# The last layer by seven block products over halves of the batch, with the activations as the stationary operand

**Trace summary.** One profiled execution on the slowest core, in us unless ns is written; L12 is line 12 of the kernel. 1 busy time (PEld: TensorE's weight loads), 2 busy tenths in 40 slices (PEclk: granted clock), 3 DMA queues, 4 the chain that ended last, 5 costly groups with the idle time before them and its releaser, 6 DMA issues.

```text
span 506.9 us, 5942 instructions
## 1 busy us (share of the span) xinstructions
PE 493.9 (97%) x2134; PEld 401.5 (79%) x2134; DVE 370.6 (73%) x379; ACT 223.8 (44%) x265; POOL 74.0 (15%) x107
## 2 busy tenths in 40 slices
PE   8889999999999999999999999999999999999995
PEld 3667788887888888878888888888888888888884
DVE  4799989657789546485686769675787788886654
ACT  1255466646456635253544635432322263433430
POOL 6000001112000063995250000000000000000000
PEclk9899999999999999999999999999999999999998
DMA  8999207998521799797896225843233296223323
GB/s 158 225 224 212 56 27 174 272 234 163 139 73 41 192 224 210 114 149 111 185 230 166 84 83 129 191 114 108 83 105 103 84 212 162 83 91 117 114 54 83
DMA packets 73645, 70.69 MB, mean 139 GB/s; under 512 B 10592, under 2 KB 49552, under 8 KB 73616
## 3 DMA queue, kind: packets, MB, share of 16 engines
q1 hardware_dynamic: 65184, 57.17, 47.4%
q0 software_dynamic: 7680, 12.61, 14.9%
q10 hardware_dynamic: 752, 0.53, 0.5%
HBM read 68.19 MB, written 2.10 MB: 139 GB/s over the span
## 4 chain that ended last, share of the span: by engine, by line
PE 77%; DVE 7%; DMA 7%; SPq 5%; issue 2%; POOL 1%; ACT 1%; ACTq 0%
PE acc L983 77%; DMA tiles<-in_L_rec_Wa 3%; DMA tiles<-in_L_rec_Wn 3%; SPq L287 2%; SPq L255 2%; DVE w_lo L689 2%; DVE x_lo L694 1%; DVE tiles L744 1%; DVE tiles L651 1%; POOL tiles L418 1%; SPq L125 1%; DVE tiles L961 1%; DVE tiles L957 1%; DVE w_lo L686 1%; DVE tiles L740 0%
## 5 line engine op out<-in xcount | busy, mean ns | idle before, releaser
L983 PE MATMUL acc<-x_hi,w_hi 128*128 128x512 f32 x704 | 274.9, 392 | 5.7 <-DVE x_lo L694 3.5
L983 PE MATMUL acc<-x_lo,w_hi 128*128 128x512 f32 x704 | 274.1, 389 | 0.0
L983 PE MATMUL acc<-x_hi,w_lo 128*128 128x512 f32 x704 | 273.9, 389 | 0.0
L983 PEld LDWEIGHTS acc<-x_hi,w_hi 128*128 128x128 f32 x704 | 132.9, 189 | 37.1 <-issue 9.4
L983 PEld LDWEIGHTS acc<-x_hi,w_lo 128*128 128x128 f32 x704 | 132.3, 188 | 27.5
L983 PEld LDWEIGHTS acc<-x_lo,w_hi 128*128 128x128 f32 x704 | 132.3, 188 | 27.3
L545 ACT CAST w_hi<-w_raw 128x1024 fp32r<-128x1024 f32 x39 | 40.9, 1048 | 112.2 <-PE acc L983 108.8
L689 DVE TENSOR_TENSOR w_lo<-w_raw,w_hi 128x1024 fp32r<-128x1024 f32 x39 | 47.7, 1222 | 55.9 <-ACT w_hi L545 55.9
L694 DVE TENSOR_TENSOR x_lo<-tiles,x_hi 128x1024 fp32r<-128x1024 f32 x68 | 82.9, 1219 | 0.2 <-issue 0.2
L551 ACT CAST x_hi<-tiles 128x1024 fp32r<-128x1024 f32 (+1 forms) x68 | 71.3, 1049 | 8.6 <-DVE tiles L651 4.9
L543 ACT CAST w_hi<-w_raw 128x512 fp32r<-128x512 f32 x48 | 27.4, 619 | 68.1 <-PE acc L983 62.2
(11 more groups left out here) (68 smaller groups left out, 176.9 us busy)
## 6 DMA issues: line engine op xcount, KB each, us to landing
tiles<-in_r_field_vectors SPq DMA_DIRECT2D x48, 256.0 KB, 7.7
w_raw<-in_L_rec_Wo SPq DMA_DIRECT2D x64, 128.0 KB, 2.7
w_raw<-in_L_rec_Wa SPq DMA_DIRECT2D x60, 128.0 KB, 2.8
landing<-in_r_field_vectors SPq DMA_DIRECT2D x24, 256.0 KB, 5.7
w_raw<-in_L_rec_Wa POOLq DMA_DIRECT2D x48, 128.0 KB, 8.0
w_raw<-in_L_rec_Wa SPq DMA_DIRECT2D x8, 512.0 KB, 3.8
w_raw<-in_L_rec_Wo SPq DMA_DIRECT2D x8, 512.0 KB, 3.8
tiles<-in_L_rec_Wn SPq DMA_DIRECT2D x24, 128.0 KB, 6.7
```

The costliest lines, as they stand in the source:

```text
L983: return nc.tensor.matmul(banks[:, b, :], w[:, b * P:(b + 1) * P], x_tile, start=start, stop=stop, skip_group_check=True)
```

**Old kernel.**

| what | value |
|---|---|
| time, median of 3 runs | 506.99 us (506.92 to 507.36) |
| the profiled execution's own time | 508.94 us |
| its span | 506.9 us |
| granted TensorE clock, mean | 0.993 |
| TensorE matmul busy | 493.9 us (97%) |
| VectorE busy | 370.6 us (73%) |
| ScalarE busy | 223.8 us (44%) |
| GpSimd busy | 74.0 us (15%) |
| moved by DMA | 70.69 MB, mean 139 GB/s |
| chain that ended last | TensorE 77%, VectorE 7%, DMA 7% |

**Computes.**

```
# x: (512, 8, 1024); every W: 1024 rows per input block, 1024 columns; all float32
t   = tanh(relu(x[:, not_idx] @ Wn1 + bn1) @ Wn2 + bn2);  iv = x with the fields not_idx set to t
and = relu(concat(iv[a], iv[b]) @ Wa1 + ba1) @ Wa2 + ba2      # two pairs (a, b)
or  = relu(concat(iv[c], iv[d]) @ Wo1 + bo1) @ Wo2 + bo2      # one pair (c, d)
out = (and.sum over its pairs + or + sum of the fields of iv in no pair) / count     # (512, 1024)
```

**Change tried.** The last layer is cut into 2 x 2 blocks of weights (output half m, input half k: Wa2 or Wo2) and 2 halves of 256 batch rows, and is computed by seven block products of four pairs each instead of eight. In a pair the activations (2 blocks x 256 batch rows) are the stationary operand and 512 weight columns are moving, so a pair is 12 matmuls and its outputs come out with batch rows on partitions. The sums of weight blocks come by accumulating DMAs issued by GpSimd; the sums of activation blocks are 16 GpSimd subtractions and additions of 128 x 512. High and low parts have rings of four pairs. Three of the finished products are kept scaled in SBUF and joined with later ones. The rest is summed partly on VectorE (27 of 36 additions), and its last block pair by ScalarE scaling and 8 GpSimd additions; it is then transposed once in 32 x 32 blocks by VectorE (four instructions), moved within SBUF by 16 DMAs, and added to the kept blocks. The output is stored by rows, without a transpose behind the last matmul.

```diff
+    rest_t = xt[:, 0:BLK, :].rearrange("p (h a) b -> p h (a b)", h=2).rearrange(
         "p h (j n) -> p h j n", n=P)
+    rest_runs = xt[:, 0:BLK, :].rearrange("p g (q n) -> p g q n", n=P)
+    rest_rows = xt[:, BLK:2 * BLK, :]
+    kept = {(m, n): xt[:, 4 * BLK + at:4 * BLK + at + 2, :] for m, n, at in ((0, 0, 0), (1, 1, 2), (0, 1, 4))}
+    kept[1, 0] = rest_rows[:, HB:HB + 2, :]
...
-        for n in range(OUT0, PAIRS):
-            half, q = divmod(n - OUT0, BLK)
-            w = wa2 if q < HB else wo2
-            fill = FILLS[n]
-            raw_free(fill)
-            sp.dma_start(raws[fill.slot], plain_src(w, 2 * (q % HB) * P, half_cols(half))
-                         ).then_inc(w_landed[fill.slot], DMA)
-            if n in (OUT0 + 2, OUT0 + 3):
-                field_half(SPARE, n - OUT0 - 2)
-        for half, first, last in ((0, 0, HB), (1, 0, HB // 2), (1, HB // 2, HB)):
-            sp.wait_ge(res_ready, half * HB + last)
-            for i in range(NQ):
-                col = half * HALF + i * P
-                sp.dma_start(
-                    out[:, col + first * Q:col + last * Q].rearrange("(j c) h -> c j h", c=Q),
-                    res[i * Q:(i + 1) * Q, half, :, first * Q:last * Q]).then_inc(stored, DMA)
-        sp.wait_ge(stored, 3 * NQ * DMA)
...
+        for step in (0, 1, 4, 5, 6):
+            for p in range(PER_STEP[3]):
...
+                load_weights(3, step, p)
+            if step == 1:
+                sp.wait_ge(rest_t_ready, HB)
+                for i in range(NQ):
+                    for q in range(NQ):
+                        sp.dma_start(rest_rows[q * Q:(q + 1) * Q, :, i * P:(i + 1) * P],
+                                     rest_runs[i * Q:(i + 1) * Q, :, q, :]).then_inc(rest_landed, DMA)
+        rows = out.rearrange("(k p) n -> p k n", p=P)
+        for n, (m, half) in enumerate(((0, 1), (1, 1), (0, 0))):
+            sp.wait_ge(res_ready, n + 1)
+            sp.dma_start(rows[:, 2 * half:2 * half + 2, half_cols(m)], kept[m, half]).then_inc(stored, DMA)
+        for t in range(2):
+            sp.wait_ge(res_ready, 4 + t)
+            for part in (slice(0, P // 2), slice(P // 2, P)):
+                sp.dma_start(rows[part, t, half_cols(1)], kept[1, 0][part, t, :]).then_inc(stored, DMA)
+        sp.wait_ge(stored, 7 * DMA)
...
+        p = HB - 1
+        to = rest[:, 2 * p:2 * p + 2, :]
+        for n in range(1, len(REST_LAST)):
+            pool.wait_ge(rest_added_last, n)
+            pool.wait_ge(rest_scaled, n)
+            nc.gpsimd.tensor_tensor(to, to, scaled, ALU.add).then_inc(rest_added_last, 1)
...
+        def add_out_columns(step, p):
+            b00, b01, b10, b11 = (out_block(k, n, p) for k in range(2) for n in range(2))
+            if step == 1:
+                pool.wait_ge(x_lo_ready, X_OUT0 + p + 1)
+                ins = nc.gpsimd.tensor_tensor(b00, b00, b01, ALU.subtract)
+            elif step == 2:
+                pool.wait_ge(x_lo_ready, X_OUT0 + 4 + p + 1)
+                pool.wait_ge(c_ready, 14 * HB)
+                ins = nc.gpsimd.tensor_tensor(b00, b00, b11, ALU.add)
+            elif step == 4:
+                pool.wait_ge(out_sums, p + 1)
+                ins = nc.gpsimd.tensor_tensor(b01, b11, b01, ALU.subtract)
+            else:
+                pool.wait_ge(x_lo_ready, X_OUT0 + 8 + p + 1)
+                ins = nc.gpsimd.tensor_tensor(b00, b00, b10, ALU.subtract)
+            ins.then_inc(out_sums, 1)
+        for p in range(4):
+            add_block(3, 1, p)
+        for p in range(4):
+            add_out_columns(1, p)
+        for p in range(4):
+            add_block(3, 2, p)
+            add_out_columns(2, p)
+        for p in range(4):
+            add_block(3, 3, p)
+            add_out_columns(4, p)
+        for p in range(4):
+            add_block(3, 4, p)
+            add_out_columns(6, p)
...
+            nc.scalar.activation(scaled, src, ACT.Copy, scale=coef[:, s:s + 1]).then_inc(rest_scaled, 1)
...
+            if n - OR0 in range(4, 12) or n == OR0 + 14:
+                scale_rest(min(n - OR0 - 4, len(REST_LAST) - 1))
...
+    scaled = hid[:, BLK + 2:BLK + 4, :]
+    def out_block(k, n, p):
+        return hid[:, k * BLK + 2 * p:k * BLK + 2 * p + 2, n * PART:(n + 1) * PART]
+    def out_columns(step, p):
+        k, n = {0: (0, 0), 1: (0, 0), 2: (0, 0), 3: (1, 1), 4: (0, 1), 5: (1, 0), 6: (0, 0)}[step]
+        return out_block(k, n, p)
+    def out_banks(step):
+        if step == 5:
+            return psum[0][:, 0:2, :]
+        return psum[1][:, 2 * (step % 2):2 * (step % 2) + 2, :]
+    def out_w(j):
+        r = j % OUT_RING
+        if r < 2:
+            return w_more[:, 2 * r:2 * r + 2, :], w_more[:, HB + 2 * r:HB + 2 * r + 2, :]
+        r -= 2
+        return whi[:, 2 * r:2 * r + 2, :], wlo[:, 2 * r:2 * r + 2, :]
+    def out_x(j):
+        r = j % OUT_RING
+        return (xhi[:, r, :].rearrange("p (u b) -> p u b", u=2),
+                xlo[:, r, :].rearrange("p (u b) -> p u b", u=2))
...
+        def out_places_free(j):
+            if j < 2:
+                act.wait_ge(x_lo_ready, X_OUT0)
+                act.wait_ge(rest_step, REST_DONE[2])
+                act.wait_ge(rest_added_last, 1)
+                act.wait_ge(pairs_done, OUT0 - 2)
+            elif j < OUT_RING:
+                act.wait_ge(pairs_done, OUT0)
+            else:
+                act.wait_ge(pairs_done, OUT0 + j - OUT_RING + 1)
+        def out_x_ready(step, p):
+            if step == 0:
                 act.wait_ge(and_added, 4)
-                act.wait_ge(w_lo_ready, OR0)
-            if n == OUT0 + HB:
+            elif step in (3, 5):
                 act.wait_ge(c_ready, 14 * HB)
-            x_hi(X_OUT0 + n - OUT0, out_columns(q))
-            if n - OUT0 in (0, 1):
-                or_hidden(n - OUT0)
+            else:
+                act.wait_ge(out_sums, (1, 2, 4, 6).index(step) * 4 + p + 1)
+        def keep_out(step):
+            act.wait_ge(pairs_done, pair_of(3, step, 3) + 1)
+            if step == 0:
+                act.wait_ge(rest_step, REST_DONE[4])
+                act.wait_ge(rest_added_last, 3)
+            m, n, scale = ((0, 0, inv), (1, 1, minus_inv), (0, 1, inv))[step]
+            nc.scalar.activation(kept[m, n], out_banks(step), ACT.Copy, scale=scale[:, 0:1]
+                                 ).then_inc(act_read, 1)
+        for step in range(STEPS):
+            for p in range(PER_STEP[3]):
+                j = 4 * step + p
+                w_ready(3, step, p)
+                out_places_free(j)
+                nc.scalar.copy(out_w(j)[0], raw_of(3, step, p)).then_inc(w_hi_ready, 1)
+                out_x_ready(step, p)
+                if step == 2:
+                    ins = nc.scalar.activation(out_x(j)[0], out_columns(step, p), ACT.Copy, scale=-1.0)
+                else:
+                    ins = nc.scalar.copy(out_x(j)[0], out_columns(step, p))
+                ins.then_inc(x_hi_ready, 1)
+                if j in (1, 3):
+                    or_hidden(j // 2)
+                elif p == 2 and step in (1, 2, 3):
+                    keep_out(step - 1)
...
+        def turn_rest(p):
+            if p == 0:
+                dve.wait_ge(rest_step, len(REST))
+                dve.wait_ge(rest_added_last, SPARE + 1)
+            half, b = divmod(2 * p, HB)
+            nc.vector.transpose(rest_t[:, half, :, b * Q:(b + 2) * Q].rearrange("p j (u r) -> p u j r", r=Q),
+                                rest[:, 2 * p:2 * p + 2, :].rearrange("p u (j c) -> p u j c", c=Q)
+                                ).then_inc(rest_t_ready, 1)
+        def add_to_kept(n):
+            m, half = ((0, 0), (1, 1), (0, 1))[n]
+            dve.wait_ge(act_read, ACT_READS_BEFORE[3] + n + 1)
+            dve.wait_ge(rest_landed, NQ * NQ * DMA)
+            at = m * HB + 2 * half
+            nc.vector.tensor_tensor(kept[m, half], kept[m, half], rest_rows[:, at:at + 2, :], ALU.add
+                                    ).then_inc(kept_added, 1)
+        def finish(step):
+            m, half, scale, added = {3: (0, 1, inv, 3), 4: (1, 1, minus_inv, 2), 5: (0, 0, inv, 1)}[step]
+            dve.wait_ge(pairs_done, pair_of(3, step, 3) + 1)
+            dve.wait_ge(kept_added, added)
+            nc.vector.scalar_tensor_tensor(kept[m, half], out_banks(step), scale[:, 0:1], kept[m, half],
+                                           ALU.mult, ALU.add).then_inc(res_ready, 1)
+        for step in range(STEPS):
+            for p in range(PER_STEP[3]):
+                j = 4 * step + p
+                n = OUT0 + j
+                w_h, w_l = out_w(j)
+                dve.wait_ge(w_hi_ready, n + 1)
+                nc.vector.tensor_tensor(w_l, raw_of(3, step, p), w_h.bitcast(F32), ALU.subtract
+                                        ).then_inc(w_lo_ready, 1)
+                x_h, x_l = out_x(j)
+                dve.wait_ge(x_hi_ready, X_OUT0 + j + 1)
+                if step == 2:
```

(185 more changed lines are left out.)

16 lines of the change are left out of this document (5 added, 11 removed).

**Effect.** The kernel now needs 6.7% more time.

The changed kernel takes 541.19 us (540.52 to 542.3), against 507.18 us (506.92 to 507.54) for the kernel before on the same chip: a ratio of 1.067, 95% interval 1.065 to 1.069, or 34 us slower. The forecast was 499.5 us.

What follows compares the result with a forecast made beforehand. TensorE was taken to bound the last layer: 10.9 - 2 - 3 + 2.5 = 8.4 us saved, less 1 us for 8 rest additions on GpSimd, so about 499.5 us, range 495 to 507.

Steps and rivals of the forecast that it cites:

- Matmuls, 336 for 384 at 0.227 us: Last layer, TensorE: 336 matmuls in place of 384 take 76.2 us instead of 87.0 us, 10.9 us less.
- The tail behind the last matmul: After the last matmul: one join of 0.7 us and a smaller store take 3.5 us, 2.5 us less than before.
- VectorE's work in the last layer: Last layer: low parts, rest additions, turns, additions and joins take VectorE about 71 us, which fits 2.72 us a pair.
- the hold by GpSimd: Last layer: GpSimd's reads stretch VectorE's 71 us to 93, ending about 512 us; chance one in eight to outweigh the saving.
- the assumed 1.38 us: Last layer: each of GpSimd's 16 activation sums takes twice VectorE's 0.69 us, holding 22 us in all.
- its 8 additions of 128x1024: Rest additions given to GpSimd: all 8 change the whole time by 1 us.
- The 2 us put for the layer's full start: Start of the last layer: about 2 us of stall, with much VectorE work due and earlier rest additions still queued.
- The move of the rest: Last layer: it competes with loads for the transfers, counted within the 3 us allowed for late weight sums.
- Weight sums and loads: Last layer: a weight sum takes about 11.5 us against 10.9 us for a step, with competing transfers; 3 us allowed.

**Why the prediction was wrong.**

The main cause of the slowdown, the largest of three: with the last layer's sums and part of the rest's additions on GpSimd, GpSimd's reads of SBUF held VectorE, which makes the low parts that every pair needs. The 24 GpSimd additions and subtractions stretched VectorE's work by 39 us (busy 411.8 us, 372.9 us where GpSimd was as busy with writes alone), and that replacement alone brought the time from 541.2 to 528.2 us. With only the 16 sums moved from GpSimd to VectorE itself the kernel, whole, took 534.1 us. Two orderings added to it: without the 16 DMAs that move the rest the kernel took 532.7 us, and with one field load behind two more weight loads 532.0 us. With all three edits together, sums and move left out, it took 509.6 us, as much as the kernel before took on that chip (508.8 us): the three make up the loss, and the forecast gain stays out even then. (The kernel before took 507.2 us on the chip of the changed kernel and 508.8 and 508.1 us on those of the experiments, so these differences may be 1 to 2 us off.)

Point by point:

- Matmuls, 336 for 384 at 0.227 us, 10.9 us less: right. The last 180 matmuls of the chain ran in 41.10 us, 0.228 us each.
- The tail behind the last matmul, 6 us before and 3.5 us forecast: nearly right, 4.1 us (536.4 to 540.5 us).
- VectorE's work in the last layer, about 71 us at the lengths it had before: this is the step that failed. It priced VectorE alone and gave the hold by GpSimd one chance in eight, as the way to 512 us. The hold was real: low parts of 128x512 took 1.11 us in place of 0.69, those of 128x1024 in the last layer's new buffers up to 3.5 us in place of 1.22, additions of the rest 1.76 us in place of 1.28. GpSimd's sums were also longer than the assumed 1.38 us, 1.6 to 2.1 us each, and its 8 additions of 128x1024, put at 1 us for the whole time, took 2.65 us each. The 2 us put for the layer's full start would have been enough without the hold: with all three causes gone TensorE ran 85 matmuls of a possible 88 from 414 to 434 us. The Trainium skill, "SBUF — State Buffer", section "Who interferes with whom", names just this pair, two SBUF inputs on VectorE against a reading GpSimd, and excepts writes and one-input instructions; the runs agree on all three: memsets left the low parts at 0.69 us, and a transpose beside a GpSimd subtraction took 1.23 us. Even as a branch it was priced too low (512 us), since the orderings below were left out.
- The move of the rest, counted within 3 us for competing transfers and weight sums: mis-sized. SyncE needed 27 us to issue its 16 DMAs (0.7 to 2.7 us each), the weights of the fifth product waited behind them, and VectorE stood 11.3 us at the addition that needs the result. Without the move the kernel took 8.5 us less. SyncE's wait of 25.2 us for the turned rest, in front of the same weights, was overlooked as well; no run took it away.
- The "or" layer, which the change had given the load of a field that stood in the last layer before: not in the sum at all. There SyncE waited 19 us for a turn by VectorE, with the weights of coming pairs behind that wait, and TensorE lost 10.7 us near 380 us. Loading the second half of the field two pairs later gave 9.2 us back.
- Weight sums and loads, 3 us allowed: too small. With all three causes gone the kernel took 509.6 us where 499.5 us had been forecast; the DMA share stood above 1 for 40 us and an accumulating DMA took 9.6 us (median) to land, where 8.9 us had been counted. With GpSimd's stand-ins for the 16 sums cut to a third as well it took 507.7 us, no gain clear of the noise, and two weight sums of 13.05 and 12.60 us stood in the chain that ended last. That transfers are the remaining 8 us is likely and not shown.

So the seven products do save their 10.9 us, and TensorE's new waits cost 46 us. Seven products in place of eight need 36 weight transfers of 512 KB where the plain layer needed 16, in less time.

**What to carry to other kernels.**

Before work is moved from a full VectorE to GpSimd, ask whether both read SBUF at the time: here a GpSimd subtraction of 128x512 held VectorE for 1.5 us on average (its two-input instructions from 436 us on took 23 us more than at their lengths without a hold, over 16 sums), while VectorE would have done it in 0.68 us. A queue that issues loads in order must not wait for a compute engine ahead of loads that others need; look at every wait of the loading engine and at what stands behind it, also in the stage before the one that is changed. When a change buys fewer matmuls with more sums, set the transfers of a pair against its shorter time before counting the gain.

**What the runs showed of the hardware.**

- A reading GpSimd instruction held a VectorE instruction with two SBUF inputs for about its own length, and GpSimd instructions in a row held it for all of them: 4.63 us and 5.72 us for a low part of 0.69 us, 3.4 us for low parts of 1.22 us. GpSimd paid little: three subtractions during the 4.63 us took 1.40 us each, one beside a transpose 1.30 us. Those of 1.75 us began 0.4 us before the end of a DMA's issue on GpSimd.
- GpSimd's memsets and its issue of DMAs did not hold VectorE: in the run with memsets low parts of 128x1024 stayed at 1.22 us.
- A move of 2 MB within SBUF by 16 DMAs of 128 KB took 0.7 to 2.7 us of issue for each and 8.6 us (median) to land. The first five, issued up to 454 us at a DMA share of 0.88, took 0.7 to 1.3 us each, the others, at 1.08, 1.5 to 2.7 us.
